# Graph 0's adjacency loaded behind the constants, and the weights turned five banks at a time behind graph 0's rows

## The diff under test

Graph 0's adjacency is issued behind the 16 bias loads, and the two score vectors of layer 3 go behind it on the same SyncE queue. The loads are counted in three semaphores: W0 with its vectors, the five weights, and the last two vectors. VectorE weighs W0's scores before any weight is turned, and W3's scores ahead of graph 0's first "elu_scale". TensorE starts with graph 0's row turns and turns the five weights ahead of the first "project", each into a bank of its own (both halves of a weight fill one 512-column bank). The banks chosen are those that graph 0 fills last: 1, 0, 6, 3 and 5. VectorE empties each in one copy of 512 columns instead of two of 256. TensorE waits for those copies only at the first step that fills one of the five banks.

```diff
+        first_fills = [bank_of[name, *args] for stage, name, *args in PE_ORDER if stage == 0 and fills_bank(name, args)]
+        SETUP_BANKS = sorted(range(8), key=lambda bank: first_fills.index(bank) if bank in first_fills else len(first_fills))[3:]
...
-            sp.dma_start(adj_in[:, :, :], adj_rows[0]).then_inc(adj_landed.sem, 16)
...
+            sp.dma_start(adj_in[:, :, :], adj_rows[0]).then_inc(adj_landed.sem, 16)
+            sp.dma_start(src_bc[:, 1], row_to_all(a3_vec, 0, D)).then_inc(last_vectors_in, 16)
+            sp.dma_start(dst_bc[:, 1], row_to_all(a3_vec, D, D)).then_inc(last_vectors_in, 16)
...
-            edge_free = Once(lambda: pool.wait_ge(setup_emptied, 5 * DC))
+            edge_free = Once(lambda: pool.wait_ge(setup_emptied, 5))
...
-            def weight(dst, src):
-                act.dma_start(dst, src).then_inc(weights_in, 16)
-
-            weight(w0, W0.rearrange("(c p) e -> p c e", p=P))
-            weight(src_bc[:, 0], row_to_all(a0_vec, 0, D))
-            weight(dst_bc[:, 0], row_to_all(a0_vec, D, D))
+            def first_weight(dst, src):
+                act.dma_start(dst, src).then_inc(first_weights_in, 16)
+
+            first_weight(w0, W0.rearrange("(c p) e -> p c e", p=P))
+            first_weight(src_bc[:, 0], row_to_all(a0_vec, 0, D))
+            first_weight(dst_bc[:, 0], row_to_all(a0_vec, D, D))
             for k, w in enumerate((Wq, Wk, Wv, Wo, W3)):
-                weight(raw_weight(k), w.rearrange("(c p) d -> p c d", p=P))
-            weight(src_bc[:, 1], row_to_all(a3_vec, 0, D))
-            weight(dst_bc[:, 1], row_to_all(a3_vec, D, D))
+                act.dma_start(raw_weight(k), w.rearrange("(c p) d -> p c d", p=P)).then_inc(weights_in, 16)
...
+            def weigh_scores(gi, w):
+                for c in range(DC):
+                    for which, a in enumerate((dst_bc, src_bc)):
+                        last = nc.vector.tensor_tensor_reduce(out=(elu_pos, elu_exp)[which][:, gi * DC + c], in0=w[:, c],
+                                                              in1=a[:, gi], scale=1.0, scalar=0.0, op0=ALU.mult,
+                                                              op1=ALU.add,
+                                                              accum_out=w_scored[gi][:, c, which:which + 1])
+                last.then_inc(scores_weighed, 1)
+                dve.wait_ge(scores_weighed, gi + 1)
+
             def weights_setup():
-                dve.wait_ge(weights_in, WEIGHT_DMAS * 16)
+                dve.wait_ge(first_weights_in, FIRST_WEIGHT_DMAS * 16)
+                weigh_scores(0, w0)
                 for k, dst in enumerate((wqT, wkT, wvT, woT, w3T)):
-                    for c in range(DC):
-                        n = k * DC + c
-                        dve.wait_ge(setup_filled, n + 1)
-
-                        nc.vector.tensor_scalar(dst[:, c], banks[n % 2][:, 0:D], -QK_SCALE if dst is wqT else 1.0,
-                                                None, ALU.mult).then_inc(setup_emptied, 1)
-                dve.wait_ge(setup_emptied, 5 * DC)
-                for gi, w in enumerate((w0, w3T)):
-                    for c in range(DC):
-                        for which, a in enumerate((dst_bc, src_bc)):
-                            last = nc.vector.tensor_tensor_reduce(out=(elu_pos, elu_exp)[which][:, gi * DC + c], in0=w[:, c],
-                                                                  in1=a[:, gi], scale=1.0, scalar=0.0, op0=ALU.mult,
-                                                                  op1=ALU.add,
-                                                                  accum_out=w_scored[gi][:, c, which:which + 1])
-                last.then_inc(scores_weighed, 1)
-                dve.wait_ge(scores_weighed, 1)
+                    dve.wait_ge(setup_filled, k + 1)
+                    nc.vector.tensor_scalar(dst[:, :, :], banks[SETUP_BANKS[k]][:, :].rearrange("p (c d) -> p c d", c=DC),
+                                            -QK_SCALE if dst is wqT else 1.0, None, ALU.mult).then_inc(setup_emptied, 1)
+
+            def last_scores():
+                dve.wait_ge(last_vectors_in, LAST_VECTOR_DMAS * 16)
+                dve.wait_ge(setup_emptied, 5)
+                weigh_scores(1, w3T)
 
             weights_ready = Once(weights_setup)
+            last_scores_ready = Once(last_scores)
...
                     weights_ready.ahead_of(name not in ("stats", "moments"))
+                    last_scores_ready.ahead_of(name == "elu_scale")
...
-            pe.wait_ge(weights_in, WEIGHT_DMAS * 16)
             pe.wait_ge(consts_made, POOL_CONSTS)
-            for k in range(5):
-                for c in range(DC):
-                    n = k * DC + c
-                    if n >= 2:
-                        pe.wait_ge(setup_emptied, n - 1)
-                    for r in range(DC):
-                        last = nc.tensor.transpose(banks[n % 2][:, r * P:(r + 1) * P],
-                                                   raw_weight(k)[:, r, c * P:(c + 1) * P], ident[:, :])
+
+            def turn_weights():
+                pe.wait_ge(weights_in, WEIGHT_DMAS * 16)
+                for k in range(5):
+                    for c in range(DC):
+                        for r in range(DC):
+                            last = nc.tensor.transpose(banks[SETUP_BANKS[k]][:, c * D + r * P:c * D + (r + 1) * P],
+                                                       raw_weight(k)[:, r, c * P:(c + 1) * P], ident[:, :])
                     last.then_inc(setup_filled, 1)
-            pe.wait_ge(setup_emptied, 5 * DC)
-            weights_ready = Once(lambda: pe.wait_ge(scores_weighed, 1))
+                pe.wait_ge(scores_weighed, 1)
+
+            weights_turned = Once(turn_weights)
+            setup_read = Once(lambda: pe.wait_ge(setup_emptied, 5))
+            last_scores_ready = Once(lambda: pe.wait_ge(scores_weighed, 2))
...
-                    weights_ready.ahead_of(name == "project")
+                    weights_turned.ahead_of(name == "project")
+                    setup_read.ahead_of(bank_of.get(step) in SETUP_BANKS)
+                    last_scores_ready.ahead_of(name == "project" and args[0] == 3)
```

More of the change, by code:

```diff
@@ L389, in done @@
             return Done(nc, ctx, order, *key)
+        first_weights_in = sem("first_weights_in")
         weights_in = sem("weights_in")
+        last_vectors_in = sem("last_vectors_in")
         biases_in = sem("biases_in")
@@ L576, in probs_before @@
             return divmod(last, NT), int(tile < P_SLOTS)
-        WEIGHT_DMAS = 5 + 1 + 4
+        FIRST_WEIGHT_DMAS, WEIGHT_DMAS, LAST_VECTOR_DMAS = 3, 5, 2
         BIAS_DMAS = 2 + 2 * GROUPS + EDGE_TYPES * DC
```

## What the kernel has to compute

```python
h = jnp.maximum(_layernorm(x), 0.0)
x = x + _L0_gnn_ref(h, adj, W0, a0)                                # h@W0, f_i + f_j, leaky relu, mask adj > 0, softmax, @Wh, elu
h = jnp.maximum(_layernorm(x), 0.0)
x = x + _L1_gnn_ref(h, adj, Wq, bq, Wk, bk, Wv, bv, Wo, bo)        # 8 heads of 32, all with W.T, mask adj == 0
h = jnp.maximum(_layernorm(x), 0.0)
x = x + _L2_gnn_ref(h, adj, e0, e1, e2, e3)                        # (h*a_c) @ h.T, by edge type c
h = jnp.maximum(_layernorm(x), 0.0)
x = x + _L3_gnn_ref(h, adj, W3, a3)                                # h@W3.T, as layer 0, no elu
```

## Baseline

| what | value |
|---|---|
| median of 3 runs | 3002.12 us (2998.23 to 3002.91) |
| the profiled execution's own time | 3001.66 us |
| its span | 2999.9 us, 65689 instructions |
| PE busy | 2829.9 us (94%) |
| DVE busy | 2343.8 us (78%) |
| ACT busy | 2271.9 us (76%) |
| POOL busy | 349.1 us (12%) |
| PE busy from 0 to 16.2 us | 0.00 us |
| PE busy from 150 to 450 us | 291.26 of 300 us, granted clock 1.00 |
| PE busy from 25.7 to 52.4 us | 15.83 of 26.7 us, granted clock 0.81 |

### Its profile

One profiled execution on the slowest core, in us unless ns is written; L12 is line 12 of the kernel. 1 busy time (PEld: TensorE's weight loads), 2 busy tenths in 40 slices (PEclk: granted clock), 3 DMA queues, 4 the chain that ended last, 5 costly groups with the idle time before them and its releaser, 6 DMA issues. The chain is left out here.

```text
span 2999.9 us, 65689 instructions
## 1 busy us (share of the span) xinstructions
PE 2829.9 (94%) x21620; PEld 2160.5 (72%) x21620; DVE 2343.8 (78%) x6234; ACT 2271.9 (76%) x5250; POOL 349.1 (12%) x362
## 2 busy tenths in 40 slices
PE   5899999999999999999999999999999999999985
PEld 3677777777777777777777777777777787777764
DVE  3687788888778888778888778888778888778873
ACT  2788777888777888777888777888777888777872
POOL 1011110111110111110111110111110111110100
PEclk8999999999999999999999999999999999999997
DMA  2223221222221222221222221222221222221210
GB/s 74 71 72 85 72 85 40 68 77 84 70 84 38 66 77 84 70 84 38 66 77 84 70 84 38 66 77 84 70 84 39 66 77 84 70 84 41 58 64 8
DMA packets 223949, 204.74 MB, mean 68 GB/s; under 512 B 82304, under 2 KB 199296, under 8 KB 223872
## 3 DMA queue, kind: packets, MB, share of 16 engines
q1 hardware_dynamic: 221664, 201.66, 22.7%
q10 hardware_dynamic: 2208, 2.10, 0.2%
HBM read 103.03 MB, written 50.33 MB: 51 GB/s over the span
## 5 line engine op out<-in xcount | busy, mean ns | idle before, releaser
L831 ACT ACTIVATE row_scores<-row_scores,rowmin 128x512 f32<-128x512 f32 x1024 | 736.6, 729 | 34.0 <-DVE rowmin L1041 33.6
L1041 DVE CUSTOM_DVE_ANT_0 row_scores<-bank,mask 128x512 f32<-128x512 f32 x1024 | 674.6, 686 | 58.5 <-PE bank L1191 19.3
L1185 PE MATMUL bank<-ident,row_scores 128*128 128x128 f32 x4096 | 552.2, 275 | 4.8 <-DVE z_hi L968 2.8
L1185 PEld LDWEIGHTS bank<-ident,row_scores 128*128 128x128 f32 x4096 | 470.3, 141 | 89.2 <-issue 30.6
L840 ACT COPY attend_probs<-bank 128x512 f32<-128x512 f32 x768 | 420.0, 588 | 8.3 <-PE bank L1185 4.5
L718 POOL TENSOR_TENSOR rstd<-veps,minus_half 128x4 f32<-128x4 f32 x128 | 130.2, 1017 | 2518.3 <-DVE veps L952 2518.3
L1191 PE MATMUL bank<-ks,qs 96*128 96x512 f16 x1024 | 340.7, 382 | 7.1 <-DMA ks<-head_parts 4.0
L779 ACT ACTIVATE hs<-xs,norm_bias,rstd 128x256 f32<-128x256 f32 x384 | 199.0, 591 | 178.3 <-POOL norm_bias L721 178.3
L1279 PE MATMUL bank<-attend_probs,values 128*32 128x128 f32 x8192 | 268.2, 276 | 0.0
L1191 PE MATMUL bank<-wh,back_probs 128*128 128x257 f32 x1024 | 251.1, 389 | 9.9 <-DVE back_probs L984 9.9
L1191 PE MATMUL bank<-w_scored,hT 128*128 128x258 f32 x1024 | 251.5, 389 | 2.8 <-ACT hT L790 1.3
(11 more groups left out here) (105 smaller groups left out, 4544.6 us busy)
## 6 DMA issues: line engine op xcount, KB each, us to landing
adj_in<-in_adj SPq DMA_DIRECT2D x32, 1024.0 KB, 6.8
qs<-head_parts SPq DMA_DIRECT2D x192, 128.0 KB, 3.0
ks<-head_parts SPq DMA_DIRECT2D x192, 128.0 KB, 2.8
x_new<-in_x SPq DMA_DIRECT2D x32, 512.0 KB, 3.8
head_parts<-hi SPq DMA_DIRECT2D x64, 256.0 KB, 2.1
head_parts<-lo SPq DMA_DIRECT2D x64, 256.0 KB, 2.4
adjc<-adjc SPq DMA_DIRECT2D x32, 512.0 KB, 7.4
adjT<-adjT SPq DMA_DIRECT2D x32, 512.0 KB, 2.8
```

The source lines that it names most:

```text
L831: nc.scalar.activation(row_scores[:, slot], row_scores[:, slot], ACT.Exp, scale=-1.0, bias=rowmin[:, gr, n:n + 1], accum_out=row_den[:, gr ...
L1041: nc.vector.tensor_tensor_reduce(out=row_scores[:, slot_of(gr, hh, t)], in0=banks[bank_of["scores", gr, hh, t]][:, :], in1=mask[0][:, t], ...
L1185: last = nc.tensor.transpose(bank[:, t * P:(t + 1) * P], src(t), ident[:, :])
```

## Forecast, written ahead of the run

The prediction took the one chain that fills the pipeline with graph 0 as the bound. Its first projection moving 7.9 us earlier gave 3002.1 - 7.9 = 2994.2; predicted 2994 us, range 2989 to 3000.

## Measured

The edit hardly moved the run time (-0.40%).

The changed kernel takes 2986.61 us, the median of six runs (2986.27 to 2988.03). The kernel before, run beside it, takes 2998.26 us (six runs, 2993.87 to 3002.91; the first three had given 3002.12). The ratio is 0.9960, with a 95% interval of 0.9947 to 0.9973 (8 to 16 us): 11.65 us faster by the medians, and more than was forecast.

A forecast was written before the change was run, and what follows sets the result against it.

The forecast's parts named there:

- the bound: Pipeline fill by graph 0: TensorE is busy 291 of 300 us afterwards, so only savings shifting that chain's start count.
- when things land and start: Before the first projection: weights in SBUF at about 12 us, about 4 us off; row turns end at about 12.9.
- the relu's end: Graph 0's rows, ahead of their turns: relu ran from 9.74 for 2.07 us, expected to end at about 10.7.
- twenty turns in 4.9 us: Weight turns after the row turns: twenty at 0.25 us each, no bank waits, putting the first projection at 17.8 us.
- The clock may take or give a microsecond or two: An allowance for the clock of a microsecond or two either way, not entered in the sum.
- everything behind it follow: After the first projection: it moves from 25.65 to 17.8, about 7.9 us, and all later work moves with it.
- the adjacency doesn't bind: Ahead of graph 0's mask multiplication: adjacency lands at about 17 to 19, transposes end near 28, needed at 32 us.
- The strongest way to no gain: Adjacency or its transposes, behind sixteen small loads, arrive at about 40 us, holding the mask multiplication: about 3002 or 3004 us.
- the forecast sum of 2994.2: Whole kernel: 3002.1 less the 7.9 us gained at the first projection gives 2994.2 us.

## Afterwards

### Why the prediction was wrong: the direction and chain were right, the gain was a third too small

**The main cause.** The change shortens the one serial chain that starts graph 0, and once the pipeline is full the lead is kept to the end. The first projection (h times W0) starts at 17.01 us instead of 25.65 (8.64 us), and the projections then run at TensorE's full clock instead of half (2.56 us more). The first gather (masked probabilities times projected features) comes 11.24 us earlier, and the whole kernel is 11.65 us faster by the medians (2998.26 to 2986.61 us). No single edit does it. Undone one at a time from the changed kernel, the edits cost at the first projection, at the first gather and where the last graph starts alone:

- adjacency back ahead of the constants: 2.93, 2.93 and 3.39 us
- W3's scores back ahead of the first projection: 2.60, 4.34 and 4.35 us
- weights turned ahead of the rows: 2.50, 2.59 and 2.09 us
- two banks with half copies instead of five: 1.05, 1.04 and 4.33 us

They add to 9.1 us at the first projection, close to the 8.64, but to 14.2 us at the last graph, where the whole change gained 12.00. So they don't simply add, and the fourth may be worth 1 us or 4; what lies behind its first gather, 2.1 us of it a longer wait for a DMA, comes from one profile. That W0's scores are computed ahead of the weights, that the loads are counted apart, and that TensorE waits for the last copies only where a bank is filled again were not undone alone. The adjacency's move alone on the kernel before gave 1.34 us at the first gather and no certain gain in time (ratio 0.9992, 0.9982 to 1.0001). With the adjacency left in its old place, the rest kept 8.31 us of the 11.24. So the larger part is TensorE's and VectorE's order: rows turned while the weights land, and nothing but the weight turns between their landing and the first projection.

**Right: the bound.** The prediction said that only the start of graph 0's chain counts, since TensorE is busy 291 of 300 us later. The conversions of the adjacency, once per graph, are 11.0 us earlier at 434 us and 12.0 us earlier at 2771 us: the lead is carried through. What a kernel lost or won at the first gather was not always what was left at the end, though: with two banks 1.04 us became 4.33.

**Right, to within a microsecond: when things land and start.** It said that the weights would be in SBUF at about 12 us, some 4 us earlier; the last landed at 12.66. TensorE's last constant came 3.57 us earlier: with only the adjacency moved, the last weight was in SBUF at 12.6 us and the two vectors behind it at 13.92 instead of 16.23, so the rest is the vectors that also left this queue. It put the relu's end at 10.7; it was 11.21, as the relu waited 0.91 us for GpSimd once ScalarE's table load was out of its way. Weight turning was to begin at 12.9; it did at 13.09. The Trainium skill's "DMA: Bandwidth & Descriptors" (section "Queues, rings and completion order") says that each DMA engine takes turns between the queues it has work for. The traces agree as far as they go: the adjacency was on another queue than the weights, and in the changed kernel the last weight took 10.8 us to land with it ahead and 6.5 with it behind.

**Slightly off: twenty turns in 4.9 us.** The prediction took 0.25 us for a turn, from eight that took 1.97. That mean includes the full length of the last turn, while turns otherwise overlap. In an unbroken run a turn takes 0.214 us at half clock and 0.11 at full (starts of the matmuls in the trace), and the twenty took 3.92 us, from 13.09 to 17.01, the last of them at full clock. Hence the first projection came at 17.01 and not at 17.8, 0.8 us of the miss.

**The step that failed: "The clock may take or give a microsecond or two", outside the sum.** The prediction read the projections of the kernel before as if their length were fixed, and let "everything behind it follow" by 7.9 us, with no term for the clock. But the first four of the sixteen matmuls took 2.09 us in the kernel before, against 1.04 in the changed one, so they ran at the half level, 1.2 GHz. The clock was worth 2.56 us of gain, more than the microsecond or two it was given. The profile prints a granted clock of 1.00 for 25.65 to 33.5 us, which hid it. The first record of a full clock (2.4 GHz) in the kernel before is at 31.6 us, near the projections' end, where their starts go from 0.43 to 0.22 us apart; in the changed kernel it is at 16.6 us, just ahead of them. TensorE had been busy since 11.36 us there, while in the kernel before it had started at 16.23 and worked in bursts broken by waits for VectorE. The Trainium skill's "TensorE: Matmul & The Clock Gate" (section "What's actually happening") says that "the default state is throttled, and activity releases the throttle"; both traces agree with it, as their first turns run at the half pace of 0.21 us each. Two runs show more of it. With 105 transposes added to the kernel before while it waited for its loads, these went from 0.21 to 0.10 us each at 5.7 us: the level follows TensorE's own work. The projections still ran at half there, behind 2.69 us of idleness, so this run gives no price. With VectorE's scores of W3 put back, TensorE idled 3.45 us ahead of the projections, the clock halved during them, and they took 7.03 instead of 5.29 us. That it was the broken row of bursts that kept the clock of the kernel before down so long is argued from the traces; no run changed the breaks alone.

**Right: the adjacency doesn't bind.** The fear was that it would come too late behind the small loads (14 of them in the trace, not sixteen). It was issued at 10.25 us (said: about 10), landed at 15.75 (said: 17 to 19, taken from the 8.8 us it needed in a crowd; with the weights nearly done it needed 5.5), and the last transpose was issued at 21.9 us and landed 2.4 us later, at about 24.3 (said: near 28). The mask multiplication wanted it at 28.60 us. The strongest way to no gain did not come about, with some 4 us to spare.

**The base.** Of the 7.6 us between the forecast sum of 2994.2 and the measured 2986.61, 3.9 come from the kernel before itself, whose median moved from 3002.12 in three runs to 2998.26 in six; 3.7 are the undersized gain (7.9 against 11.65), of it 2.6 the clock and 0.8 the turns. Either of the two alone would have left the time between 2990.3 and 2990.5 us, inside the range; it took both to leave it. The changed kernel's six runs lie within 1.8 us, those of the kernel before within 9.

**Open.** Why the last graph's run alone took 41.3 us in one profile and 37.7 in the other. It also took 41.3 us with the 105 added transposes and 37.5 to 38.0 in the other five profiles, the one with only the adjacency moved among them, at different granted clocks. The kernel before has runs near 2998 and others near 3002 us, a distance like that of the two lengths, and its profiled execution was one of 3001.66; that the one makes the other is not shown. One profile of each kernel doesn't tell whether the start of the kernel has a part in it.

### What to carry to other kernels

At a cold start, list what the first long chain really needs and count those loads apart; put work whose inputs come first into the wait, and send big loads that are wanted late behind small ones that are wanted now. Price such a change by the whole chain up to where the pipeline is full, and check the pace of its matmuls against later ones: here the projections at half clock cost 2.56 us, about as much as the adjacency's place in the queue. Moving one load alone may give little where the engines' order still holds the chain. And measure an edit behind the filled pipeline too: with two banks again, the one profile shows 1 us lost at the first gather and 4 us at the last graph.

### What the runs showed of the hardware

- The granted clock in the profile reads 1.00 ahead of the first recorded change, also where TensorE is at half pace: 19 transposes in 4.00 us from 1.7 us, 39 in the next 4.00 us, both printed at 1.00. Early in a kernel the pace of equal matmuls is the better witness.
- The half clock can last long where TensorE works in bursts: in the kernel before, and in the one with only the adjacency moved, the turns of weights and rows and most of the projections ran at half pace, up to 31.6 and 31.2 us, although TensorE had work from 16.23 and 13.92 us on. In the changed kernel the full clock came at 16.6 us after work from 11.36 us, with the alternation of banks behind the rows at 14.9 us after work from 11.39, and with W3's scores put back at 14.5 us after work from 11.45.
- The clock can halve in the middle of work that follows an idle stretch: after 3.45 us of idleness and 1.7 us of projections it fell, and 128x258 matmuls went from 0.22 to 0.43 us each (W3's scores put back).
- In the changed kernel, 1 MB moved from the front of one queue to its end brought the last 256 KB load of the other queue down from 10.8 to 6.5 us to land, and the 1 MB load itself from 9.2 us to 5.5. The same move alone in the kernel before brought 9.7 down to 7.2 and 8.8 to 6.1.
